# Macaron block on one core: another order at the hand-over from attention to the second FFN

## What was changed

Nothing is computed that was not computed before; the instructions are the same ones in another order, with two waits and two PSUM banks changed.

- PE: u0 and u1 stand directly behind `outputs(fifteen)`, ahead of `turn_o(out15)` and of group 1's `turn`; `turn_o(out15)` stands ahead of group 1's `turn`; group 3's `turn` stands one `down_half` and two units earlier.
- DVE: `norm_squares` and `norm_variance` of out15 and group 2's `moments` stand ahead of group 1's `centre`; `hidden` of u0 stands behind `add_y(out15)` and group 3's `moments`; group 3's `centre` and `low_part` stand earlier.
- POOL: group 1's root stands ahead of `gate_o(fifteen)`, and all roots stand ahead of the shared expert's low halves.
- ACT: `copy_o(out15)` stands ahead of u0's `half`; group 3's `apply` and `high` stand earlier.
- PSUM: group 3's `turn` goes into bank 7, and waits for all 16 `add_y` in place of group 2's `low_part`; the router's result goes into bank 6, and waits for group 2's `low_part` in place of the `add_y`.

```diff
-        xt_ps = [bank[6:8], bank[6:8], [bank[6], bank[6]]]
-        router_ps = [bank[5][:, 0:NC * ER], bank[7][:, 0:NC * ER]]
+        xt_ps = [bank[6:8] * 2, bank[6:8] * 2, [bank[6]] * 3 + [bank[7]]]
+        router_ps = [bank[5][:, 0:NC * ER], bank[6][:, 0:NC * ER]]
...
 ACT
             apply(2, 1)
+            copy_o(*out15)
             half(1, 0, 0, True, 0)
-            copy_o(*out15)
             high(2, 1)
             half(1, 0, 0, True, 1)
             apply(2, 2)
             half(1, 0, 1, True, 0)
             high(2, 2)
+            apply(2, 3)
             half(1, 0, 1, True, 1)
-            apply(2, 3)
+            high(2, 3)
             half(1, 0, 2, True, 0)
             half(1, 0, 2, True, 1)
-            high(2, 3)
             act.preload_act_table(ACT.Sigmoid)
...
 POOL
             root_o(*out14)
+            tokens(2, 1, 2)
             gate_o(*fifteen)
-            tokens(2, 1, 2)
             root_o(*out15)
-            tokens(2, 2, 3)
-            rest_of(IH * SPF, 0, 0)
-            tokens(2, 3, NG)
-            for u in range(1, IH * NG):
+            tokens(2, 2, NG)
+            for u in range(IH * NG):
                 rest_of(IH * SPF + u, u // IH, u % IH)
...
 DVE
             norm_shares(*fifteen)
-            centre(2, 1)
             norm_squares(*out15)
             norm_variance(*out15)
             moments(2, 2)
+            centre(2, 1)
             norm_apply(*out15)
             first = IH * SPF
-            hidden(1, first, 0, False)
             add_y(*out15)
             moments(2, 3)
+            hidden(1, first, 0, False)
             low_part(2, 1)
             centre(2, 2)
             hidden(1, first + 1, 1, False)
             hidden(1, first + 2, 0, False)
+            centre(2, 3)
             low_part(2, 2)
             hidden(1, first + 3, 1, False)
-            centre(2, 3)
-            for j in range(2):
-                add_half(1, 0, 0, j)
-                hidden(1, first + 4 + j, j, False)
             low_part(2, 3)
+            add_half(1, 0, 0, 0)
+            hidden(1, first + 4, 0, False)
+            add_half(1, 0, 0, 1)
+            hidden(1, first + 5, 1, False)
             route_z(1)
...
 PE, turn
+                elif k == 2 and g == 3:
+                    pe.wait_ge(S["y_added"], NC)
                 elif k == 2:
                     pe.wait_ge(xt_lo_done, n)
...
 PE, router
                 if f and g == 0:
-                    pe.wait_ge(S["y_added"], NC)
+                    pe.wait_ge(xt_lo_done, NG * 2 + 3)
...
 PE
             outputs(*fifteen)
+            unit(1, 0, 0, 0, False)
+            unit(1, 0, 0, 1, False)
+            turn_o(*out15)
             turn(2, 1)
-            unit(1, 0, 0, 0, False)
-            turn_o(*out15)
-            unit(1, 0, 0, 1, False)
             out_proj(*out15)
             unit(1, 0, 1, 0, False)
             turn(2, 2)
             unit(1, 0, 1, 1, False)
             down_half(1, 0, 0, 0)
+            turn(2, 3)
             unit(1, 0, 2, 0, False)
             down_half(1, 0, 0, 1)
             unit(1, 0, 2, 1, False)
             down_half(1, 0, 1, 0)
-            turn(2, 3)
             for g in range(NG):
                 router(1, g)
```

More of the change, by code:

```diff
@@ L309, in high @@
                     act.wait_ge(S["projected"], NC)
-                act.activation(xt_hi[:, g * GW:(g + 1) * GW], xt_ps[k][g % 2][:, :], ACT.Copy,
+                act.activation(xt_hi[:, g * GW:(g + 1) * GW], xt_ps[k][g][:, :], ACT.Copy,
                                scale=XS).then_inc(xt_hi_done, 1)
@@ L769, in low_part @@
                 dve.wait_ge(xt_hi_done, NG * f + g + 1)
-                nc.vector.scalar_tensor_tensor(xt_lo[:, g * GW:(g + 1) * GW], xt_ps[f][g % 2][:, :], XS,
+                nc.vector.scalar_tensor_tensor(xt_lo[:, g * GW:(g + 1) * GW], xt_ps[f][g][:, :], XS,
                                                xt_hi[:, g * GW:(g + 1) * GW], ALU.mult,
@@ L1184, in turn @@
                 for c in range(GT):
-                    i = nc.tensor.transpose(xt_ps[k][g % 2][:, c * P:(c + 1) * P], xn[:, g % 2, c, :], ident)
+                    i = nc.tensor.transpose(xt_ps[k][g][:, c * P:(c + 1) * P], xn[:, g % 2, c, :], ident)
                 i.then_inc(xt_turned, 1)
```

## The computation

```python
x = x + 0.5 * ffn(layernorm(x))     # the first FFN
x = x + attn(layernorm(x))          # attention over learned slots
x = x + 0.5 * ffn(layernorm(x))     # the second FFN, same weights

# ffn: a shared expert for every token, and the best 2 of 8 routed experts
shared   = (silu(x @ gate0) * (x @ up0)) @ down0
probs    = sigmoid(x @ router_w.T + bias);  scores, idx = top_k(probs, 2)
scores  /= scores.sum();  w = scatter(idx, scores)          # 8 weights a token
routed   = sum_e w[:, e] * ((silu(x @ gate_e) * (x @ up_e)) @ down_e)

# attn, 4 heads of 32, 64 slots a head; its last steps, for each chunk of 128 tokens:
on = o * rsqrt(mean(o * o) + eps) * gnorm_w                 # norm of a head's output
y  = (on * g * sigmoid(g)) @ Wo                             # and x = x + y
```

## Baseline

| | us |
|---|---|
| median of 3 runs | 502.81 (502.51 to 502.88) |
| the profiled execution | 503.0 |
| its span, first to last instruction | 501.2 |
| PE busy | 453.2 |
| DVE busy | 423.8 |
| ACT busy | 298.7 |
| POOL busy | 147.3 |

### Profiler output for the unedited kernel

The page is one execution under the profiler, slowest core; times in us unless marked ns, Lnnn a source line. Parts: engine busy times, 40 slices in busy tenths (PEclk is TensorE's granted clock), DMA queues, the critical chain, the costliest instruction groups (busy, mean ns, idle before and its releaser), DMA issues. The chain is left out here.

```text
span 501.2 us, 12246 instructions
## 1 busy us (share of the span) xinstructions
PE 453.2 (90%) x3935; PEld 318.4 (64%) x3935; DVE 423.8 (85%) x1162; ACT 298.7 (60%) x627; POOL 147.3 (29%) x194
## 2 busy tenths in 40 slices
PE   0789999999999798999999999968899999999996
PEld 0445555666666476778888888853555666666664
DVE  3689999999999973799999999964588999999996
ACT  3655555555555576677878787644745555555553
POOL 2205499900000235345445464524320000000000
PEclk9999999999999989999999999976899999999999
DMA  6101320000000000000000000000000000000002
GB/s 216 32 1 33 98 78 1 2 0 0 0 0 0 3 1 1 1 1 2 0 0 0 0 0 0 2 0 0 1 3 2 1 0 0 0 0 0 0 0 84
DMA packets 6703, 7.06 MB, mean 14 GB/s; under 512 B 818, under 2 KB 5170, under 8 KB 6676
## 3 DMA queue, kind: packets, MB, share of 16 engines
q1 hardware_dynamic: 6532, 6.33, 4.1%
q10 hardware_dynamic: 144, 0.39, 0.2%
HBM read 5.67 MB, written 1.05 MB: 13 GB/s over the span
## 5 line engine op out<-in xcount | busy, mean ns | idle before, releaser
L330 ACT ACTIVATE h_hi<-h 128x512 f16<-128x512 f32 x144 | 90.7, 630 | 134.7 <-DVE h L848 134.7
L848 DVE SCALAR_TENSOR_TENSOR h<-bank,gate_s 128x512 f32<-128x512 f32 x144 | 99.4, 690 | 31.0 <-ACT gate_s L325 23.3
L1220 PE MATMUL bank<-w_hi,h_hi 128*128 (+1 forms) x576 | 106.1, 221 | 13.5 <-DVE h_lo L854 8.8
L1234 PE MATMUL bank<-xt_hi,w_hi 128*128 128x512 f16 x288 | 111.8, 388 | 2.4 <-DVE xt_lo L770 2.4
L1235 PE MATMUL bank<-xt_hi,w_lo 128*128 128x512 f16 x288 | 111.9, 389 | 0.0
L1236 PE MATMUL bank<-xt_lo,w_hi 128*128 128x512 f16 x288 | 111.9, 388 | 0.0
L1220 PE MATMUL bank<-w_hi,h_lo 128*128 (+1 forms) x576 | 105.6, 220 | 0.0
L1220 PE MATMUL bank<-w_lo,h_hi 128*128 (+1 forms) x576 | 105.5, 220 | 0.0
L854 DVE TENSOR_TENSOR h_lo<-h,h_hi 128x512 f16<-128x512 f32 x136 | 96.8, 712 | 0.1
L837 DVE SCALAR_TENSOR_TENSOR x<-bank,wts,x 128x128 f32<-128x128 f32 x288 | 86.4, 342 | 2.0 <-POOL wts L696 1.4
L325 ACT ACTIVATE gate_s<-bank 128x512 f32<-128x512 f32 x144 | 83.7, 581 | 3.0 <-PE bank L1236 3.0
(11 more groups left out here) (168 smaller groups left out, 824.8 us busy)
## 6 DMA issues: line engine op xcount, KB each, us to landing
wf<-in_w_ffn SPq DMA_DIRECT2D x8, 384.0 KB, 3.7
x<-in_x SPq DMA_DIRECT2D x4, 256.0 KB, 4.7
out_dram<-x SPq DMA_DIRECT2D x4, 256.0 KB, 2.3
cst<-in_consts SPq DMA_DIRECT2D x1, 455.0 KB, 5.1
wf<-in_w_ffn ACTq DMA_DIRECT2D x1, 384.0 KB, 3.9
wqkvg<-in_w_qkvg SPq DMA_DIRECT2D x1, 256.0 KB
wslots<-in_w_slots SPq DMA_DIRECT2D x3, 64.0 KB
wo<-in_w_out SPq DMA_DIRECT2D x1, 64.0 KB
```

Source lines behind the costliest of these rows:

```text
L330: act.activation(h_hi[:, g, ih, :], h32[:, ih, :], ACT.Copy).then_inc(hhi_done, 1)
L848: nc.vector.scalar_tensor_tensor(h32[:, ih, :], up_ps[ih][:, :], HS / (XS * WS), gate_s[:, ih, :], ALU.mult, ALU.mult).then_inc(hmul_done, 1)
L1220: i = mm(dst, hp[:, g, ih, c * P:(c + 1) * P], wcols(wp, e, at, D), start=(k == 0), stop=(k == 3 * IH - 1))
L1234: mm(ps[:, :], wcols(w_hi, e, at, P), xt_hi[:, ts], start=True, stop=False)
```

## Timing with the edit

New time over old: 0.9945, so faster.

The changed kernel takes 500.07 us in the median of 6 runs (498.93 to 501.01), the kernel before beside it 502.66 (501.70 to 504.33); the ratio is 0.9945, 95% interval 0.993 to 0.9961. It is faster by 0.55%, 2.6 us in the medians, where 3.0 were forecast. The profiled execution took 500.32, its span is 498.5.

The account below looks back on a forecast made before the run. PE bounds the kernel from 378.6 us, its start set by a DVE and ACT chain; 3.1 - 0.7 + 0.4 + 0.2 = 3.0 us earlier gives 500.0 profiled, 499.8 median, range 498.9 to 501.6.

Parts of the forecast that it names:

- The bound: From 378.6 to 490 us PE is always busy at clock 1.00; the end moves as much as that stretch's beginning.
- To `add_y` and u1's `hidden`: Chain from chunk 15's `o_square`: `add_y` at 338.9 for 343.93, u1's `hidden` at 343.5 for 346.61; gain 3.1 us.
- the clock falls under the two units: Rival: clock falls at 336.0, u0 and u1 end at 337.9 (339.5 if slow throughout); 1.05 us lost, 500.9; chance 0.15.
- The new chain: Reordered steps from chunk 15's outputs to u1's `hidden`, added up from row distances, reaching it at 343.5.
- The 0.7 given back: On DVE, group 3's `low_part` and the first `add_half` now stand before u4's `hidden`: 1.35 for 0.60, 0.7 us lost.
- the 0.4 won for the scores: Scores waited 0.38 for `route_z` because group 3 was turned last; turning it earlier removes that, 0.4 us won.
- u7's 0.2 won: u7's silu waited 0.42 for PE, about half hidden by DVE's work; PE being earlier wins 0.2 us.
- The costs put at nothing: New waits of group 3's `turn` and the router, POOL's root order, and `norm_apply` beside POOL: all priced at 0.
- the rival of contention: `norm_apply` slows beside POOL's root for group 2, costing up to 0.47 us: 500.3; chance 0.08.
- The second hole: PE's wait for group 1's `low_part`: moves to 338.5 to 343.0 without closing; PE may restart at the lower clock.
- PE stays at the lower clock: Rival: after its second wait PE stays slow, needing 16.5 us from 343.1, scores at 361, about 504.2; chance 0.06.
- absorption: Rival: DVE's load from u4 to the scores sets u6's silu, so the gain vanishes, 502.8; chance 0.08.

Follow-up runs that it names:

- e8: Changed kernel plus 12 matmuls on zeros in PE's idle stretch between `out_proj` of chunk 15 and u2: 499.36 us, ratio 0.9948.
- e3: Changed kernel with u0 and u1 behind `out_proj` of chunk 15 instead of ahead of its `turn_o`: 501.21 us, ratio 0.9974.
- e11: Kernel before with only u0 and u1 moved ahead of group 1's `turn` on PE: 500.36 us, ratio 0.9951.
- e10: Kernel before plus 20 matmuls of zeros in PE's waits in attention's last step and behind it: 502.21 us, ratio 0.9991.
- e1: Changed kernel with group 3's `turn`, banks, waits, `apply`, `high`, `centre` and `low_part` back in their old places: 499.68 us, ratio 0.9943.
- e6: Changed kernel with ACT doing the next unit's silu before `h_hi`, group 1's and 2's steps out of u0's way, other moves: 495.69 us, ratio 0.9864.
- e9: Pipelined e6 plus the 20 matmuls of zeros of e7: 495.41 us, ratio 0.9843.
- e5: Changed kernel with the shared expert's first `add_half` ahead of group 3's `low_part` on DVE: 499.37 us, ratio 0.9937.
- e7: Changed kernel plus 20 matmuls of zeros in PE's waits in attention's last step and behind it: 498.6 us, ratio 0.9923.

## Looking back

### Why the prediction was right, and where its terms were off

*The bound.* It held: nothing behind 378.6 changed, PE still has that stretch to itself at 1.00, and the end moved by what the last wait for `h_lo` moved, 2.67 us.

*To `add_y` and u1's `hidden`: 3.1 forecast, 2.47 in the two profiles, 2.44 with zeros in both.* `norm_apply` was forecast for 337.32 and came at 337.18. `add_y` was forecast for 338.9 and came at 339.41: `out_proj` stood behind units that ended at 338.25 and not at 337.0.

By the sign that the prediction named, starts 0.43 apart in u1, this is the rival "the clock falls under the two units", at 0.15 there. The units' end lies between its two cases (337.9 and 339.5), but its price was set too high: 0.68 and not 1.05, and 1.64 in e8, where both units were slow throughout, and not 2.6; the clock was back for the turns behind them (granted 1.00 from 338 to 340 in the changed kernel). What failed is a premise of the forecast: "the granted clock was still 1.00" at 334.4 was read from one execution and taken for a property of the kernel. "Still" misreads that execution too. The windows just ahead in the profile of before:

```profile
330.00:332.00 2.00, 2.00 (x11) 1.84 (x10) 1.08 (x3) 0.37 (x1) 0.31 (x1) 0.50 0.00 0
332.00:334.00 2.00, 1.63 (x14) 1.39 (x13) 1.88 (x10) 0.77 (x2) 0.00 (x0) 0.81 0.00 0
```

The clock had just come back. When it does so differs from run to run. Of the ten profiles with no added zeros ahead of the outputs, seven show 0.50 for the stretch 332 to 334, among them the changed kernel's; before, e3 and e11 show 0.81 to 1.00. PE's instructions up to there are the same in all ten. The Trainium skill, TensorE: Matmul & The Clock Gate, section The HAM clock gate, says that the moment of switching varies from run to run; these profiles agree. Over the six runs of the changed kernel the mean granted clock and the time go together: 498.93 and 499.12 us at 0.990, 500.69 and 501.01 at 0.982. In e10 they do not (501.59 at 0.982, 502.21 at 0.990), so the mean clock is not all that sets a run's time.

*The new chain and the old one.* The forecast priced the new chain at 9.05 us and it took 9.01 at the full clock, so the waits and the overlap that it named are the right ones. The 12.16 from which it subtracted is one execution's; with 11.45 (e10) the gain up to u1 would have been 2.4. That the profiled total came within 0.4 us of 3.0 is in part luck: 0.63 was missing at u1, 0.16 of it came back from u1 to u6, and 0.10 because o1 was earlier. That 0.10 is itself a balance: `p_t` of the last step was 1.59 earlier than in the profile of before (327.15 against 328.74), ahead of everything that was moved, and 1.49 of it was lost from there to o1, with the clock longer at the lower level (0.50 from 328 to 334, where before had 0.84, 0.50 and 0.81).

*The 0.7 given back and the 0.4 won for the scores: together 0.3 lost, measured 0.14.* Each was too small, in opposite directions: u1 to u5 became 0.99 longer (9.62 to 10.61), u5 to u6 0.85 shorter (5.77 to 4.92). Group 3's `high` was priced at nothing because it "still stands once in ACT's row". That holds for the sum alone: it left the stretch between u5 and the scores, where it was on the path, and went into the one before u4.

*u7's 0.2 won:* 0.22, but not for the reason given. With group 3's turn at its old place it is gone in e1 (2.43), but there in e10 and e11 (2.21, 2.20), so an earlier PE is not what it needs. What tells the profiles apart is the clock at u6 and u7: in before it fell to 0.52 and 0.63 from 360 to 364, in e1 to 0.60 and 0.55 from 358 to 362; in the other eleven, all at 2.20 or 2.21, it was 1.00 there. So the number came true because the clock fell there in the profile of before. It fell in two of the four profiles with the old place and in none of the nine with the new one; whether the place has a part in that is open.

*The costs put at nothing.* `norm_apply` beside POOL's power took 0.28, so the rival of contention (500.3) is out; the row beside the power was the right one to go by. The router's and the turn's new waits do not show in the trace. The second hole cost nothing more, by e8, in this order: the rival "PE stays at the lower clock" is out, and so is absorption, since u6's silu came at 358.94 with 358.4 forecast.

*Which part does it.* The prediction had the units ahead as a filling of the first hole that would "cost nothing as long as the clock holds", and the early `out_proj` as the gain. Both are ways to the same gain: by the medians e11 gets 2.0 us of it from the units alone, e3 1.65 without them. The prediction did not ask what one part would be worth without the other.

### What to carry to other kernels

In a chain that runs round several engines, price a change from one fixed event to the next by the rows between them, and test its parts alone as well as together: two parts that shorten the same stretch need not add. A granted clock read from one profile is that run's; where a stage has PE waiting in short holes, give the sum at either level and put the difference into the range, and compare distances only between profiles with the same clock in that stretch. Once the order of steps is good, look for engines that hand each other one piece at a time: here, an order in which ACT begins the next unit before it finishes the last was worth 4.4 us on top, more than the change itself, though it held other moves as well.

### What the runs showed of the hardware that was not expected

A small DVE instruction stood still beside POOL. In e6, the shift of 128x4 numbers took 1.11 us; in the changed kernel all 12 of them take 0.13 to 0.22. DVE and POOL of e6 (line numbers of that kernel):

```profile
345.33 1.11 DVE L777 SCALAR_TENSOR_TENSOR shift<-mv,rstd 128x4 f32<-128x4 f32 x1 [0.29 <-POOL rstd L567]
```

```profile
344.26 1.04 POOL L567 TENSOR_TENSOR rstd<-var_e,power 128x4 f32<-128x4 f32 x1
345.27 1.15 POOL L703 TENSOR_TENSOR h_lo<-h,h_hi 128x512 f16<-128x512 f32 x1
```

It begins with POOL's `h_lo` of 128x512 and ends with it (346.44 and 346.42); e9 shows the same pair (343.69 with 1.11 beside 343.63 with 1.15). The 0.22 is the same thing in small: that shift begins at 343.39, late in POOL's `h_lo` of 342.44 to 343.59, and ends at 343.61. e1, e5, e7 and e8 have such a shift of 0.22 as well, each ending 0.02 behind POOL's `h_lo`. Group 3's `apply` on ACT waited 1.96 us in e6, the last 1.11 of them for the shift. The rule that the prediction weighed (the Trainium skill, GPSIMD Engine Reference, section Specifications: shared SBUF interfaces, contention with instructions of two SBUF inputs) fits here. It did not show for `norm_apply` beside POOL's power, where it was POOL that took 1.18 in place of 1.04. There the two began at the same moment (337.18), while POOL's `h_lo` was already running when the shift came. Whether that decides was not tried.
